# A graph layer in which three edges of ten leave the indirect gathers and are sorted into lists and picked by matrix products

**Profiler page.** One profiled execution on the slowest core, in us unless ns is written; L12 is line 12 of the kernel. 1 busy time (PEld: TensorE's weight loads), 2 busy tenths in 40 slices (PEclk: granted clock), 3 DMA queues, 4 the chain that ended last, 5 costly groups with the idle time before them and its releaser, 6 DMA issues.

```text
span 4136.6 us, 66765 instructions
## 1 busy us (share of the span) xinstructions
PE 2568.9 (62%) x18445; PEld 2355.6 (57%) x18445; DVE 1392.1 (34%) x5248; ACT 1299.2 (31%) x2719; POOL 3064.0 (74%) x3261
## 2 busy tenths in 40 slices
PE   6876665665665665666656655756656666566565
PEld 5765555555555555555555555755555555565554
DVE  3633333333333333333333333533333333343333
ACT  4532322322222222223223223522222232342232
POOL 3777777777777777777777777777777777777775
PEclk8655555555555555555555555555555555555555
DMA  7522222222222222222222223422222222232222
GB/s 209 167 81 75 75 76 76 75 76 75 75 76 76 76 76 75 76 76 75 76 76 75 76 76 89 134 76 75 76 75 76 76 75 76 82 105 76 76 75 62
DMA packets 299636, 345.96 MB, mean 84 GB/s; under 512 B 80148, under 2 KB 246290, under 8 KB 299595
## 3 DMA queue, kind: packets, MB, share of 16 engines
q0 software_dynamic: 103168, 211.49, 19.2%
q1 hardware_dynamic: 195044, 129.06, 10.8%
q10 hardware_dynamic: 1383, 4.95, 0.3%
HBM read 321.68 MB, written 23.50 MB: 83 GB/s over the span
## 4 chain that ended last, share of the span: by engine, by line
POOL 72%; issue 24%; PE 1%; POOLq 1%; DMA 1%; DVE 0%; ACT 0%; SPq 0%; ACTq 0%; DVEq 0%
POOL rows L511 72%; DMA rows<-in_x_dram 1%; PE pre_ps L1013 0%; PE win_ps L1080 0%; POOLq L507 0%; POOLq L46 0%; PE xT_ps L1005 0%; POOLq L509 0%; POOLq L36 0%; ACT rows L575 0%; PE win_ps L1031 0%; ACT arrays L681 0%; PE pre_ps L1069 0%; SPq L399 0%; PE win_ps L1090 0%
## 5 line engine op out<-in xcount | busy, mean ns | idle before, releaser
L511 POOL DMA_INDIRECT rows<-A_tab,src_now x3224 | 3048.4, 946 | 986.3 <-issue 981.9
L1080 PE MATMUL win_ps<-arrays 128*128 128x64 f32 x6448 | 1469.0, 422 | 1456.9 <-DVE arrays L771 1434.8
L1080 PEld LDWEIGHTS win_ps<-arrays 128*128 128x128 f32 x6448 | 1406.9, 330 | 1516.7 <-DVE arrays L771 1494.6
L782 DVE SCALAR_TENSOR_TENSOR arrays<-rows,meta_now,pre_ps 128x128 f32<-128x128 f32 x3224 | 868.3, 341 | 2534.4 <-DMA rows<-A_tab,src_now 2507.8
L646 ACT ACTIVATE arrays<-arrays 128x1024 f32<-128x1024 f32 x403 | 425.3, 1055 | 1714.3 <-DVE arrays L782 1714.3
L1069 PE MATMUL pre_ps<-b_part,spread 64*128 64x128 bf16 x9672 | 589.5, 309 | 18.0 <-ACT spread L629 15.7
L1069 PEld LDWEIGHTS pre_ps<-b_part,spread 64*128 64x128 bf16 x9672 | 483.1, 141 | 66.4 <-ACT spread L629 16.5
L636 ACT COPY win_sum<-win_ps 128x64 f32<-128x64 f32 x403 | 85.7, 213 | 926.9 <-PE win_ps L1080 926.9
L624 ACT ACTIVATE apart<-at_row,spread_no 128x512 bf16<-128x512 bf16 x403 | 284.4, 706 | 16.1 <-DMA at_row<-at_tab 15.9
L771 DVE TENSOR_TENSOR arrays<-xT_ps,meta_now 128x512 f32<-128x512 f32 x403 | 278.5, 691 | 13.7
L629 ACT ACTIVATE spread<-apart 128x512 bf16<-128x512 bf16 x403 | 253.6, 629 | 83.0 <-ACT apart L624 80.6
(11 more groups left out here) (75 smaller groups left out, 480.9 us busy)
## 6 DMA issues: line engine op xcount, KB each, us to landing
rows<-A_tab,src_now POOLq DMA_INDIRECT x3224
at_row<-at_tab SPq DMA_DIRECT2D x806, 64.0 KB
b_part<-B_tab SPq DMA_DIRECT2D x806, 48.0 KB
B_tab<-arrays SPq DMA_DIRECT2D x24, 384.0 KB, 2.8
rows<-in_x_dram SPq DMA_DIRECT2D x24, 256.0 KB, 3.2
A_tab<-rows SPq DMA_DIRECT2D x24, 256.0 KB, 3.0
arrays<-in_x_dram SPq DMA_DIRECT2D x24, 256.0 KB, 3.9
out_dram<-arrays SPq DMA_DIRECT2D x24, 256.0 KB, 2.6
```

The source lines that it names most:

```text
L511: nc.gpsimd.indirect_dma_start(out=rows[:, slot, t, :], out_offset=None, in_=A_tab, in_offset=bass.IndirectOffsetOnAxis(ap=src_now[:, slot ...
L782: last = nc.vector.scalar_tensor_tensor(out=hid[:, slot % 2, t, :], in0=rows[:, slot, t, :], scalar=meta_now[:, slot % RING, 1, t:t + 1], ...
L1080: last = nc.tensor.matmul(win_ps[:, slot, 0:WINDOW], hid[:, slot, t, :], onehot[:, ring_slot, t, :], start=(t == 0), stop=(t == TILES - 1))
```

**Old kernel.**

- median of three runs: 4137.15 us
- profiled execution: 4138.33 us, span 4136.6 us
- POOL (GpSimd) busy: 3064.0 us, 74%
- PE (TensorE products) busy: 2568.9 us, 62%, mean granted clock 0.513 of full
- DVE (VectorE) busy: 1392.1 us, 34%
- ACT (ScalarE) busy: 1299.2 us, 31%
- 3224 indirect gathers: 3048.4 us busy, 986.3 us idle before them, 981.9 of it "issue"
- chain that ended last: POOL 72%, issue 24%, PE 1%

**Computes.**

```python
# x (12500,128), src and dst (412500,) sorted by dst, edge_weight (412500,)
x_i = x[src] * edge_weight[:, None]
x_j = x[dst]
h = relu(concat([x_i, x_j], axis=1) @ W1 + b1)     # W1 (256,128)
messages = h @ W2 + b2                             # W2 (128,128)
out = zeros(12500, 128).at[dst].add(messages)
y = layernorm(x + out)                             # eps 1e-5
```

**Change tried.** 280 blocks keep the old way. The remaining edges form 33 lists of 30 tiles (3840 edges); one list is handled beside each eight blocks, in two steps. A list is first sorted by kind (50 kinds: 49 pairs of 128-node chunks of src, and one for edges to the node itself): VectorE makes one-hots of the kinds, TensorE counts ranks, and products with one-hots of the rank place each edge's words in a slot of its kind (128 slots each). In the next body the slots go by in 13 packs of up to four kinds. For each pack the whole-chunk rows of A, now kept as three bf16 parts, are loaded, and one-hots pick the rows by products; B is picked from a window of 128 nodes. ScalarE weighs and takes the relu, VectorE adds, and a float32 product with a one-hot of the destination sums. PSUM is shared anew: the blocks' hidden products and sums have one buffer each. Indices and weights of blocks come from DRAM instead of SBUF. The node stage runs as a whole after the last block. The path for edges that fit no window or slot stays, behind the flag.

```diff
+LIST_TILES = 30
+LIST = LIST_TILES * P
+GROUP_CHUNKS = 2
+SLICE = 4
...
+    while BODIES * TILES * BLOCK + (BODIES - 2) * LIST < E:
+        BODIES += 1
+    STD = BODIES * TILES
+    LISTS = BODIES - 2
...
+    KINDS = CHUNKS // GROUP_CHUNKS + 1
+    PACKS = -(-KINDS // 4)
...
+            def find_places(k, i):
+
+                n = slice_tiles(i)
+                dve.wait_ge(before_ready, k * SLICES + i + 1)
+                hold(dve, placing, (k * SLICES + i) * 2)
+                nc.vector.tensor_tensor(ranks[:, 0:n, :], digits[:, i % 2, 0:n, :], before_ps[:, 0:n, :],
+                                        ALU.mult).then_inc(ranked, 1)
+                hold(dve, loaded, k * SLICES + i - 1)
+                nc.vector.tensor_tensor(load[:, i % 2, 0:n, :, :],
+                                        digits[:, i % 2, 0:n, :].unsqueeze(3).broadcast_to((P, n, KINDS, WORDS)),
+                                        word_ps[:, i * SLICE:i * SLICE + n, :].unsqueeze(2)
+                                        .broadcast_to((P, n, KINDS, WORDS)), ALU.mult).then_inc(load_ready, 1)
+                dve.wait_ge(ranked, k * SLICES + i + 1)
+                nc.vector.tensor_reduce(place[:, 0:n], ranks[:, 0:n, :], AX.X, ALU.add).then_inc(placing, 1)
+                dve.wait_ge(placing, (k * SLICES + i) * 2 + 1)
+                nc.vector.tensor_tensor(place_hot[:, i % 2, 0:n, :], rank_ps.unsqueeze(1).broadcast_to((P, n, P)),
+                                        place[:, 0:n].unsqueeze(2).broadcast_to((P, n, P)),
+                                        ALU.is_equal).then_inc(placing, 1)
...
+            def spread_kinds(k, q):
...
+                for c in range(GROUP_CHUNKS):
+                    last = nc.vector.scalar_tensor_tensor(
+                        out=a_spread[:, q % 2, c, 0:n], in0=slot_row[:, q % 4, 0, 0:n], scalar=lane[:, c:c + 1],
+                        in1=rank_ps[:, 0:1].broadcast_to((P, n)), op0=ALU.is_equal, op1=ALU.mult)
+                last.then_inc(a_spread_ready, 1)
...
+            def add_slots(k, q):
...
+                nc.vector.tensor_tensor(slot_hid[:, q % 3, 0:n, :], slot_hid[:, q % 3, 0:n, :], b_ps[:, 0:n, :],
+                                        ALU.add).then_inc(slot_z, 1)
...
             def spread_window(s, slot):
 
                 pe.wait_ge(spread_ready, s + 1)
-                pe.wait_ge(win_loaded[slot], rounds(s, slot, RING, 2 * DMA) + 2 * DMA)
-                hold(pe, z_ready, s - 1)
+                pe.wait_ge(block_loaded[slot], rounds(s, slot, RING, BLOCK_LOADS) + BLOCK_LOADS)
+                hold(pe, z_ready, s)
...
+            def gather_a(k, q):
...
+                hold(pe, weighed, k * PACKS - PACKS + q)
+                for j in range(pack_kinds(q)):
+                    for c in range(GROUP_CHUNKS):
+                        for part in range(3):
+                            last = nc.tensor.matmul(a_ps[:, j, :], a_spread[:, q % 2, c, j * P:(j + 1) * P],
+                                                    a_pack[:, q % 3, 2 * j + c, part, :],
+                                                    start=(c == 0 and part == 0), stop=(c == 1 and part == 2))
+                last.then_inc(a_gathered, 1)
+
+            def gather_b(k, q):
...
+                hold(pe, slot_z, k * PACKS - PACKS + q)
+                for j in range(pack_kinds(q)):
+                    for part in range(3):
+                        last = nc.tensor.matmul(b_ps[:, j, :], b_spread[:, q % 2, j * P:(j + 1) * P], b_list[:, part, :],
+                                                start=(part == 0), stop=(part == 2))
+                last.then_inc(b_gathered, 1)
+
+            def scatter_slots(k, q):
...
+                for j in range(pack_kinds(q)):
+                    last = nc.tensor.matmul(list_ps, slot_hid[:, q % 3, j, :], slot_hot[:, q % 2, j, :], start=False,
+                                            stop=False, skip_group_check=True)
+                last.then_inc(list_scattered, 1)
...
+            def pack_step(k, j):
+                if 0 <= j + 1 < PACKS:
+                    gather_a(k, j + 1)
+                if 0 <= j - 1 < PACKS:
+                    scatter_slots(k, j - 1)
+                if 0 <= j + 1 < PACKS:
+                    gather_b(k, j + 1)
```

More of the change, by code:

```diff
@@ new lines, in gnn_kernel @@
+        place = in_list_room(SLICE)
+        b_list = in_list_room(3 * D // 2).bitcast(BF16).rearrange("p (k d) -> p k d", k=3)
+        l_src = in_list_room(LIST_TILES).bitcast(I32)
+        l_meta = in_list_room(2 * LIST_TILES).rearrange("p (a t) -> p a t", a=2)
+        l_high, l_low, l_same, l_self, l_pad, l_over, l_low1, l_left, l_kind = \
+            (in_list_room(LIST_TILES) for _ in range(9))
+        l_w = in_list_room(LIST_TILES).bitcast(BF16).rearrange("p (k t) -> p k t", k=2)
+        slot_meta = in_list_room(2 * KINDS).rearrange("p (a g) -> p a g", a=2)
@@ L257, in gnn_kernel @@
         at_stored = sem("at_stored")
-        at_loaded = [sem(f"at_loaded{i}") for i in range(RING)]
-        win_loaded = [sem(f"win_loaded{i}") for i in range(RING)]
+        block_loaded = [sem(f"block_loaded{i}") for i in range(RING)]
+        apart_ready = sem("apart_ready")
         spread_ready = sem("spread_ready")
@@ L286, in gnn_kernel @@
         chunk_copied = sem("chunk_copied")
[L288 to L297, removed]
+        xe_loaded = ld_x
+        sum_staged = sem("sum_staged")
+        back_ready = sem("back_ready")
+        y_ready = sem("y_ready")
+        st_ready = sem("st_ready")
+        mv_ready = sem("mv_ready")
+        std_ready = sem("std_ready")
+        rstd_ready = sem("rstd_ready")
+        shift_ready = sem("shift_ready")
+        o_ready = sem("o_ready")
+        o_stored = [sem(f"o_stored{i}") for i in range(NODE_RING)]
         block = ctx.enter_context(nc.Block())
@@ L331, in transfers, with x_transfers @@
             return rounds(q, slot, NODE_RING, DMA) + DMA + extra
+        def x_transfers(slot):
+            last = (QUADS - 1) % NODE_RING == slot and chunks_in(QUADS - 1) > 1
+            return DMA * (len(range(slot, QUADS, NODE_RING)) + (1 if last else 0))
         def all_stored(eng, stored, extra=0):
-            for slot in range(NODE_RING):
-                uses = len(range(slot, QUADS, NODE_RING))
-                eng.wait_ge(stored[slot], DMA * (uses + (extra if slot == (QUADS - 1) % NODE_RING else 0)))
+            ring = len(stored)
+            for slot in range(ring):
+                uses = len(range(slot, QUADS, ring))
+                eng.wait_ge(stored[slot], DMA * (uses + (extra if slot == (QUADS - 1) % ring else 0)))
         def load_edges(eng, to, array, g, signal):
@@ L351, in rounds, with slice_tiles, pack_kinds, ring_uses @@
             return (i - slot) * (each // ring)
[L353 to L364, removed]
+        def slice_tiles(i):
+            return min(SLICE, LIST_TILES - i * SLICE)
+        def pack_kinds(q):
+            return 4 if q < PACKS - 1 else LAST_PACK
+        def ring_uses(ring, slot):
+            return len(range(slot, PACKS, ring))
+        def packs_before(k, q, ring):
+            slot = q % ring
+            return (k - 1) * ring_uses(ring, slot) + q // ring
+        def pack_extra(k, q):
+            return 0 if q % 3 != (PACKS - 1) % 3 else k if q == PACKS - 1 else k - 1
+        def pack_steps(i):
+            at = [0, 0, 2, 4, 6, 8, 10, 13, 16]
+            return range(at[i] - 2, at[i + 1] - 2)
+        def main_stretch(eng, body):
+            for k in range(3):
+                body(k, counts=True, consumes=k > 0, finishes=k > 1)
+            with eng.Fori(3, LISTS, 1) as k:
+                body(k, counts=True, consumes=True, finishes=True)
+            body(LISTS, counts=False, consumes=True, finishes=True)
+            body(LISTS + 1, counts=False, consumes=False, finishes=True)
+        def all_engines(eng, stretch, settle, nodes, general):
+            stretch()
+            settle()
             eng.wait_ge(flag_ready, 1)
@@ L376, in _ @@
             sp.dma_start(w2_sb[:, :], W2).then_inc(ld_w, DMA)
[L377 to L385, removed]
             def load_x(q, slot):
@@ L392, in _ @@
                 load_x(q, q)
+            with nc.allow_non_contiguous_dma(reason="one word of each block and list, once"):
+                sp.dma_start(base_row[:, :], dst[0:STD * BLOCK].rearrange("(a s b) -> a s b", a=1, b=BLOCK)[:, :, 0]
+                             ).then_inc(base_loaded, DMA)
+                sp.dma_start(list_row[:, 0, 0:LISTS - 1], dst[STD * BLOCK:STD * BLOCK + (LISTS - 1) * LIST]
+                             .rearrange("(a s b) -> a s b", a=1, b=LIST)[:, :, 0]).then_inc(base_loaded, DMA)
+                sp.dma_start(list_row[:, 0, LISTS - 1:LISTS],
+                             dst[STD * BLOCK + (LISTS - 1) * LIST:STD * BLOCK + (LISTS - 1) * LIST + 1]
+                             .rearrange("(a n) -> a n", a=1)).then_inc(base_loaded, DMA)
+            sp.wait_ge(bias_split, 5)
```

(176 more changed lines are left out.)

900 lines of the change are left out of this document (589 added, 311 removed).

**Effect.** The edit cost 0.65% of the run time.

The changed kernel takes 4163.6 us (median of four, 4159.31 to 4169.77). The kernel before takes 4137.82 us beside it. The ratio is 1.0065, 95% interval 1.0053 to 1.0078: slower by 0.65%, where 3,650 us had been forecast.

A forecast was written before the change was run, and what follows sets the result against it. VectorE's 85 us a body stood just above GpSimd's 80, with TensorE's clock deciding; a body was put at 97 us. 35 bodies (3,395), set-up 160, node stage 80 and end 15 gave 3,650 us, range 3,300 to 4,350.

The forecast's parts named there:

- the side that had been given a chance of 0.24: Whole kernel: the changed kernel is slower than the one before; faster had 0.74, within 0.2% had 0.02.
- GpSimd's relief: Edge stage: 2,240 gathers take 2,796 us instead of 4,024, so 1,228 us come off GpSimd.
- VectorE's work: Per body: 40 us of list operations, 20 for loads, ranks and preparation, and 8 x 3.1 for blocks need 85 us.
- The clock between its two levels: TensorE in the lists' stage: the clock rises in the new products but does not hold; 143 us at 1.2 GHz, 72 at 2.4.
- The fixed parts: Outside the bodies: set-up 160 us, node stage 80 us, end 15 us.
- the clock staying at half: Rival, lists' stage: TensorE bounds each of 33 bodies at 143 us, kernel about 4,950 us; no chance of its own given.
- With single-buffered products and in-order queues I put a body at 97 us: Lists' stage: a body takes 97 us, above VectorE's 85 and GpSimd's 80; 35 bodies take 3,395 us.

**Why the prediction was wrong.**

The forecast was 3,650 us, faster, with a body (eight blocks and one list) at 97 us; 4,163.6 us was measured, slower by 0.65%. That lies inside the stated range of 3,300 to 4,350 us, but on the side that had been given a chance of 0.24.

**The main cause.** A closed round of hand-overs sets the pace of the lists' stage, and ScalarE's queue order makes it long. In a block that handles two packs of the list, 15.3 us in the one read, each engine starts only when another ends: weighted sum on VectorE, relu on ScalarE, then one-hots for later work, then the weighing, picks on TensorE, more one-hots that wait for these picks, the second weighing, the addition on VectorE. Letting ScalarE weigh before it makes the lists' one-hots, with all work kept, took the kernel from 4,163.6 to 3,788.5 us (ratio to the kernel before 0.9162, interval 0.9146 to 0.9178) and a body from 113.5 to 101.8 us. So 375 of the 514 us between forecast and measurement came back with the order of one queue. The gain has two parts. With TensorE's clock full throughout, a block with two packs took 13.8 us before the swap (two of the 96 fourth to sixth blocks of the 32 bodies) and 12.3 after it (66 of 96). Where the clock fell, the slower products stand in the round and lengthen it: to 14.8 to 16.5 us before the swap, at a mean clock of 0.94 to 0.79, and to 13.9 to 15.6 after it, at 0.87 to 0.83. How the swap keeps the clock up was not tested by itself.

**What was right.** GpSimd's relief: 2,240 gathers keep 0.95 us of busy time each, and the busy time of the gathers fell by 926 us. VectorE's work: 85 us a body was said; its busy time is 79 (0.69594 x 113.5). The clock between its two levels: TensorE was said to need 72 us at 2.4 and 143 at 1.2 GHz; it is busy 87 us at a mean of 0.84 of full. The fixed parts: set-up 160 us as said, node stage and end 82 where 95 were said. The forecast named the clock staying at half as the strongest way to a slower kernel; that did not happen. (Its price, 4,950 us, is added up too low: 33 bodies of 143 us, two of 80, set-up, node stage and end make 5,134.)

**The step that failed.** "With single-buffered products and in-order queues I put a body at 97 us" gave waiting 12 us on top of VectorE's 85, without working them out. VectorE idles 34.5 us of a body of 113.5 instead. Over 32 bodies the 16.5 us between 97 and 113.5 are 528 us, a little more than the whole miss of 514; the first body, 125 us long, adds 28, the last two, 157 together, give 37 back, and the node stage with the end 13. The single buffers had been seen, but no round was drawn through the three queues. It could have been: its operations are in the diff, in the order in which each engine runs them.

**Where the gain on GpSimd went.** A body does eight blocks and 30 tiles of 128 edges, 94 gathers' worth. At the old pace of 1.25 us a gather that is 117.5 us, so a body of 113.5 us gains 4 us. In all, the old gathers ran from 75 to 4,105 us, 4,031 us; the new edge stage, from its first weighted sum at 162 us to the node stage at 4,075, takes 3,913, a gain of 118 us. The old gathers began under the set-up and set the pace from there; the new stage gains nothing by gathers made early, since it isn't bound by them, and starts 87 us later. The node stage, mostly hidden between blocks before, takes 82 us with the end, where 31 were left after the last gather: 51 us lost. The balance, a loss of about 21 us, is the difference of the two spans (4157.5 and 4136.6).

**Not the load.** With most of the kind one-hots left out, in the changed kernel's order, VectorE was busy 12 us less in a body, and the body lost 1.8 us. With 200 of 450 picking products of each list left out, a body lost 4.2 us; TensorE was busy only 8 us less there, as its clock was lower (0.79 in place of 0.84), so this run alone would not rule its load out. Weighing first does: with all work kept, a body got 11.7 us shorter, while TensorE's busy time in it fell by 4 us and VectorE's not at all. Work taken off an engine that stands in a round came back, for the larger part, as waiting.

**What stays open.** Weighing first leaves 101.8 us a body against VectorE's 79. Part of the rest is the clock: 20 of 32 bodies take 96 to 99.3 us and twelve 102 to 110, and in the fourth to sixth blocks the longer times are those at a lower clock. Blocks at the full clock stay at 12.3 us, also with the blocks' one-hots moved last in ScalarE's queue (103.5 us a body, with the full clock in fewer blocks). Adding the window sum after the places gave little (3,768.9 us, 101.7 us a body): the wait for one product of TensorE was replaced by that for another. With weighing first and the 200 products left out, a body took 112.6 us at a granted clock of 0.71. So the speed of TensorE matters there; what makes the clock fall in some blocks, and what bounds the 12.3 us, is not settled.

**What to carry to other kernels.**

When work moves from one full engine to three half-full ones, do not add up their loads: follow one item through all queues, in each engine's program order, until it comes back to where it began. The length of that round is the period; its sign here was that every engine was busy 51 to 75% and that they waited for one another. If an engine's clock can change, work the round out at either level. In an in-order queue, put what another engine waits for ahead of what is only made in advance, and check that work made in advance does not itself wait for the round.

**What was not expected of the hardware.**

Less work went with a slower clock and a longer time. In the kernel that weighs first, TensorE was busy 82% of the time at a granted clock of 0.87; with 200 picking products fewer per list it was busy 79% at 0.71 and the kernel took 4,111 instead of 3,789 us (one run with the products left out, the median of four with them). In the changed kernel's order the same cut took the clock from 0.84 to 0.79, and the time fell all the same. A busy TensorE did not mean a full clock either: the kernel before was 100% busy at 0.50 from 160 to 200 us, with window sums and half-height products. The two levels show in one operation: sixteen window-sum products of a block take 1.95 us in the kernel that weighs first and 3.62 in the one with the products left out. The Trainium skill, page "TensorE: Matmul & The Clock Gate", Part 1, says that the throttled state is the default and that activity releases it. The traces here agree in so far as the mean clock rose from 0.71 to 0.87 with the 200 products per list put in; the 40 us at 100% busy and 0.50 show that not every busy stretch released it.
